# A two-layer attention and expert kernel: ScalarE's evictions of q and of k as four items between exponentials, and the first half's output product, statistics and gate pieces one tick forward

## The chip, the cores and the metric

One core of a Trainium2 chip. The time is the device time of one execution in microseconds (us), the median over runs. The profile is of one further execution.

## The reference, cut to what matters

Four sequences of 512 tokens, 128 features, 16 heads of 8. A causal attention with a modulated layer norm ahead of it, then, for each sequence, the two best of four experts, each a full encoder layer (unmasked attention, layer norm, feed-forward of 512, layer norm), weighted and added.

```python
mod = (_silu(L0_c) @ L0_wmod).reshape(L0_c.shape[0], 6, 1, -1)
sa, ca, ga, sb, cb, gb = (mod[:, i] for i in range(6))     # ga, gb bounded away from 0
h = _layernorm(x, axis=-1) * (1 + ca) + sa
x = x + ga * attn(h, Wq, bq, Wk, bk, Wv, bv, Wmix, bmix)   # causal, 16 heads
h = _layernorm(x, axis=-1) * (1 + cb) + sb
x = x + gb * moe(h, ...)
# moe: gate_logits = h.mean(axis=1) @ gate_w.T + gate_b; the 2 largest of 4, softmax weights;
# an expert: o = attention(h) @ ow.T + ob; x1 = ln(h + o); ff = relu(x1 @ l1w.T + l1b) @ l2w.T + l2b; ln(x1 + ff)
```

## The kernel before, in words

**Units and bodies.** There are twelve units of attention: 0 to 3 are the causal first half ("A"), one for each sequence, and 4 to 11 the experts' ("B"), two for each sequence. The program is a row of bodies, u = -2 to 12. Body u does the main attention of unit u, the row maxima of its second half and of unit u + 1 (`late`), the preparation of unit u + 2 up to q and k (`early`), and what follows attention for unit u - 1 (`post`). So bodies 0 to 3 have masked main steps, 4 to 11 unmasked ones; `early` is A in bodies -2 to 1 and B in 2 to 9; `post` is A in 1 to 4 and B in 5 to 12.

**Ticks, slots, items.** A body has 16 ticks (four groups of heads, four tiles of 128 keys) of four slots. The order on every engine comes from one walk over (body, tick, slot): first the slot's steps, then the items listed for that (tick, slot) in `ATTN_ITEMS`, `LATE_ITEMS`, `EARLY_ITEMS`, `POST_ITEMS` (equal places in the order early, late, attention, post). Each engine has its own branch for an item's name and passes over names it has none for. There is no planner: places are written by hand, and an engine works strictly in this order.

**Steps.** TensorE (`TENSOR_ORDER`): slot 0: T0; slot 1: T1, S0, S1, T2, P; slot 2: S2; slot 3: T3, S3.
- T (line 930, in masked bodies with a small masking product, line 933, behind it): scores of 128 keys by up to 512 queries in a ring of three banks `st_ps`; ScalarE's exponential (line 790) reads it. T number i waits until exponential i - 3 is done; the first T of a body waits for all before it and for the rows `off0`, which SyncE puts into `qstk`.
- S (line 913): scores of 128 queries by the keys, in a shared bank; VectorE takes the row maximum (line 1160 masked, line 1163 unmasked).
- P (line 956): the four heads' products with v of the tick before, once all its exponentials are done.

Masked T and exponential are 512, 384, 256 and 128 wide in the ticks 0 to 3 of a group of four, masked S 128 to 512. Unmasked they are all 512.

**Shared banks.** Four banks of PSUM (`shared`) go round in the order of use: each S and each item with a product takes the next. TensorE waits, ahead of a user's first matmul, until the user four places before is evicted: for an S the semaphore `max_done`, for an item `act_free` (ScalarE) or `dve_free` (VectorE), counted in the order in which each engine evicts (`by_act`, `by_dve`). In a body with early B the users around q are q (6,0), S0, S1 (6,1), S2 (6,2), S3 (6,3), k (7,0) and so on; with early A they are q (9,1), off3 (9,1), S2, S3 (9,3), S0, S1 (10,1), S2, k (10,2), S3 (10,3), then h2T (11,0) where there is a post A.

**q and k.** TensorE makes q = Wq h (line 996, two instructions of 512 columns in fp32), then k. ScalarE reads the bank twice in one item: into `q_f` in fp32 (line 829) and into `q_parts` in bf16 (line 833; waiting until the scratch stores of the unit before are out), and frees the bank. GpSimd subtracts the two (line 693), ScalarE rounds the rest (`q2`, line 837), GpSimd subtracts again (line 697); SyncE stores the three parts to a scratch tensor (`scrq`, `scrk`) and reads them back stacked (`stk0` to `stk3`).

**Post A** (a unit of the first half): O0, O1 (turned back to tokens), aT (turned to features; ScalarE), opA (the output product, 8 instructions, line 1000; VectorE multiplies, line 1206), x2 (adds, line 1210), st2, ag2 (layer-norm statistics, lines 1098, 1105), nm2 and no2 (GpSimd: the inverse root and four normalising instructions), h2 (GpSimd, three instructions), h2T (four transposes; ScalarE evicts with its accumulator on, line 853; SyncE stores x2, h2 and h2_T), gsum (VectorE), gate (a product with `h_sum_b`, line 1069; VectorE: logits, their maximum, the difference `lsh`, line 1228; ScalarE: `lexp`, line 857, which waits for `lsh`), rank, pick, sel (VectorE, 5, 5 and 4 small instructions). SyncE reads the chosen experts' numbers for the B loads of the next body.

**Other items named later**: off0 to off3 (GpSimd's split of the maxima `mx0` to `mx3` turned by TensorE, line 965; ScalarE copies, line 809; SyncE puts them into `qstk`, line 480), v (product (4,0), ScalarE's eviction), hT and x1T (transposes of normalised rows), vp (GpSimd puts v in place).

Of the kernel before, what the change touches and what calls it, by code (L numbers as in the profile page):

```python
# [28 lines left out]
ACT = mybir.ActivationFunctionType  # L29
# [27 lines left out]
def kind(u):  # L57
# [23 lines left out]
        (0, 1, "loadA"), (2, 3, "ln1s"), (3, 1, "ln1a"), (4, 0, "nm1"), (5, 2, "no1"), (8, 0, "hT-"), (8, 0, "hT"), (9, 1, "q"),  # L81
        (10, 2, "k"), (11, 2, "q2"), (12, 2, "scrq"), (12, 2, "k2"), (13, 2, "scrk"),
    ],
    "B": [
        (2, 0, "loadB"), (6, 0, "q"), (7, 0, "k"), (8, 2, "q2"), (9, 2, "k2"),
# [6 lines left out]
        (3, 2, "aT-"), (3, 2, "aT"), (5, 1, "opA-"), (5, 1, "opA"), (5, 3, "x2"),  # L92
        (6, 1, "st2"), (6, 2, "ag2"), (6, 2, "nm2"), (8, 0, "no2"), (9, 0, "h2"), (11, 0, "h2T-"), (11, 0, "h2T"), (12, 0, "gsum"),
        (13, 0, "gate"), (13, 2, "rank"), (14, 0, "pick"), (14, 2, "sel"),
# [63 lines left out]
class Shared:  # L158
# [3 lines left out]
    def __init__(self):  # L162
# [9 lines left out]
        def item(b, name):  # L172
            nonlocal last
            what = name.rstrip("-")
            if what not in MISC:
                return
            if what in ONE_PIECE or name != what:
                assert last is None, (last, name)
                self.users.append((b.u, what))
                last = (b.u, what)  # L180
            assert last == (b.u, what), (last, name)
            if name == what:
                last = None
                self.full.append((b.u, what))
                (self.by_act if what in BY_ACT else self.by_dve).append((b.u, what))
# [16 lines left out]
def adaln_kernel(nc, x, w_attn, cols_attn, row_attn, w_exp, rows_exp, gate_wT, gate_b, cT, wmod, out):  # L202
    ctx = ExitStack()
    with ctx:
# [111 lines left out]
        def bank(b, name):  # L316
            return shared[:, use.bank((b.u, name)), :]
# [455 lines left out]
        def _(act):  # L773
# [29 lines left out]
            def full(b, name):  # L803
                act.wait_ge(misc_full, use.n_full[b.u, name])
# [7 lines left out]
            def item(b, name):  # L812
# [10 lines left out]
                elif name in ("q", "k"):  # L823
                    v = u + 2
                    full(b, name)
                    col = 0 if name == "q" else 1
                    bias = cols_a[:, col:col + 1] if v < NA else w_in[:, v % 2, 3 * D + col:3 * D + col + 1]
                    whole, parts = (q_f, q_parts) if name == "q" else (k_f, k_parts)
                    nc.scalar.activation(whole[:, :], bank(b, name), ACT.Identity, bias=bias)
# [3 lines left out]
                    nc.scalar.activation(parts[:, 0, :], bank(b, name), ACT.Identity, bias=bias).then_inc(act_free, 1)  # L833
# [525 lines left out]
```

## Time and profile before

| | us |
|---|---|
| three runs | 736.14, 736.57, 744.15 |
| median | 736.57 |
| the profiled execution | 735.43 |
| its span, first to last instruction | 733.7 |

Busy in the span: TensorE 678.2 us (92%), VectorE 522.0 (71%), ScalarE 470.1 (64%), GpSimd 288.9 (39%). Mean granted clock of TensorE 0.972. The exponentials are the costliest line of ScalarE (768, 372.8 us), the unmasked maxima of VectorE (512, 327.9), T, S and P of TensorE (259.5, 247.3, 185.0).

How to read it: busy time of a matmul is modelled and holds its latency, so two that follow each other closely overlap in the records; the distance of their starts is what the engine spends on the first. A time in brackets behind a row is the engine's idle time just before it, with what ended it. The stretches: up to 48 us the loads and bodies -2 and -1, bodies 0 to 3 start at about 48, 93, 141 and 187 us, body 4 at 234, bodies 5 to 11 at 288 to 648 in steps of 60, the last post work from 701 on.

### The profile page before, as it was taken

How to read it: one execution, taken by the hardware profiler on the slowest of the kernel's cores; microseconds unless marked ns; L12 is line 12 of the kernel's file. 1: busy time of each engine (PE TensorE's matmuls, PEld its weight loads, DVE VectorE, ACT ScalarE, POOL GpSimd, SP SyncE). 2: the span in 40 equal slices, each digit the busy share in tenths (PEclk: the TensorE clock that was granted, in tenths of full speed). 3: DMA queues.
4: the chain of work that ended last, by engine and by line, in shares of the span. 5: the costliest groups of instructions: out<-in, count | busy, mean ns of one | idle time of the engine just before them, and what ended most of it. 6: DMA issues, size and time to landing. Idle time of an engine off the chain costs nothing.

```text
span 733.7 us, 12885 instructions
## 1 busy us (share of the span) xinstructions
PE 678.2 (92%) x4184; PEld 286.4 (39%) x4184; DVE 522.0 (71%) x1438; ACT 470.1 (64%) x994; POOL 288.9 (39%) x643
## 2 busy tenths in 40 slices
PE   5499998899999999999999999999999999999975
PEld 2134354454443432434334334344343433433433
DVE  3467676787789889867877876886787787686133
ACT  3137666667676687685786677677668666667721
POOL 5233336235161161182262454426418235045252
PEclk9659999999999999999999999999999999999997
DMA  2762452827427246342415425215343341140010
GB/s 79 189 204 65 134 138 64 238 57 222 120 75 222 60 126 178 98 124 76 142 35 162 144 65 164 88 60 163 78 133 98 99 121 34 34 122 14 2 54 16
DMA packets 81787, 78.76 MB, mean 107 GB/s; under 512 B 6580, under 2 KB 78388, under 8 KB 81720
## 3 DMA queue, kind: packets, MB, share of 16 engines
q1 hardware_dynamic: 81720, 77.93, 37.1%
q8 instruction: 34, 0.56, 0.3%
q14 instruction: 33, 0.27, 0.1%
HBM read 44.81 MB, written 32.52 MB: 105 GB/s over the span
## 4 chain that ended last, share of the span: by engine, by line
PE 76%; DVE 6%; ACT 6%; POOL 4%; issue 4%; DMA 2%; SPq 1%; POOLq 0%; DVEq 0%; ACTq 0%
PE pv_ps L956 21%; PE shared L913 18%; PE st_ps L930 17%; PE shared L996 7%; PE shared L1007 4%; ACT probs L790 3%; PE shared L1000 3%; PE shared L990 2%; PE shared L984 2%; DVE masked L1160 1%; DVE neg_max L1163 1%; PE st_ps L933 1%; DMA k_scratch<-k_parts 1%; PE shared L965 1%; ACT att_u L801 1%
## 5 line engine op out<-in xcount | busy, mean ns | idle before, releaser
L790 ACT ACTIVATE probs<-st_ps 128x512 f32<-128x512 f32 (+3 forms) x768 | 372.8, 546 | 147.6 <-PE st_ps L930 99.9
L1163 DVE TENSOR_REDUCE neg_max<-shared 128x1 f32<-128x512 f32 x512 | 327.9, 683 | 77.6 <-PE shared L913 73.0
L930 PE MATMUL st_ps<-qstk,kstk 75*128 75x512 bf16 (+3 forms) x768 | 259.5, 356 | 12.6 <-ACT probs L790 11.3
L913 PE MATMUL shared<-kstk,qstk 72*128 72x512 bf16 (+3 forms) x768 | 247.3, 362 | 9.4 <-DVE neg_max L1160 3.8
L956 PE MATMUL pv_ps<-probs,vpad 128*32 128x512 f32 (+3 forms) x1536 | 185.0, 554 | 0.7 <-ACT probs L790 0.7
L1160 DVE CUSTOM_DVE_ANT_0 masked<-shared,mask_q 128x128 bf16<-128x128 f32 (+3 forms) x256 | 113.3, 487 | 46.2 <-PE shared L913 45.1
L913 PEld LDWEIGHTS shared<-kstk,qstk 72*128 72x128 bf16 x768 | 73.5, 99 | 175.0 <-DVE neg_max L1163 70.9
L930 PEld LDWEIGHTS st_ps<-qstk,kstk 75*128 75x128 bf16 x768 | 74.7, 98 | 84.5 <-ACT probs L790 34.7
L632 POOL CAST max_parts<-neg_max 128x16 bf16<-128x16 f32 x48 | 9.5, 198 | 144.0 <-DVE neg_max L1163 84.9
L933 PE MATMUL st_ps<-mask_k,id_b 128*128 128x128 bf16 x256 | 55.4, 222 | 0.0
L956 PEld LDWEIGHTS pv_ps<-probs,vpad 128*32 128x32 f32 x1536 | 30.3, 108 | 63.8 <-ACT probs L790 34.0
L643 POOL TENSOR_SCALAR var_e<-mv 128x4 f32<-128x4 f32 x22 | 5.0, 228 | 123.0 <-DVE mv L1105 122.9
L996 PE MATMUL shared<-x_T,w_post 128*128 128x512 f32 x64 | 34.6, 631 | 0.9 <-ACT x_T L860 0.9
L1007 PE MATMUL shared<-w_post,hid 128*128 128x128 f32 x256 | 34.2, 278 | 0.8 <-ACT hid L865 0.8
L1007 PEld LDWEIGHTS shared<-w_post,hid 128*128 128x128 f32 x256 | 32.5, 192 | 5.2 <-issue 1.7
L720 POOL TENSOR_TENSOR x_pre<-h_post,rows_post 128x512 f32<-128x512 f32 x8 | 10.2, 1271 | 60.6 <-DMA x_post<-out_x 38.2
L1272 DVE TENSOR_TENSOR t<-shared,x 128x128 f32<-128x128 f32 x32 | 9.2, 288 | 31.3 <-PE shared L1007 31.3
L865 ACT ACTIVATE hid<-shared,w_post 128x512 f32<-128x512 f32 x32 | 22.2, 695 | 13.1 <-PE shared L996 13.1
L933 PEld LDWEIGHTS st_ps<-mask_k,id_b 128*128 128x128 bf16 x256 | 25.6, 100 | 11.4 <-issue 2.2
L693 POOL TENSOR_TENSOR q_r<-q_f,q_parts 128x512 f32<-128x512 f32 x11 | 12.7, 1157 | 36.5 <-ACT q_parts L833 36.5
L644 POOL TENSOR_TENSOR rstd<-var_e,minus_half 128x4 f32<-128x4 f32 x22 | 22.8, 1039 | 1.8
L801 ACT ACTIVATE att_u<-pv_ps 128x512 f32<-128x512 f32 x24 | 14.3, 598 | 12.3 <-PE pv_ps L956 12.2
(156 smaller groups left out, 629.6 us busy)
## 6 DMA issues: line engine op xcount, KB each, us to landing
qstk<-q_scratch SPq DMA_DIRECT2D x48, 288.0 KB
kstk<-k_scratch SPq DMA_DIRECT2D x48, 288.0 KB
q_scratch<-q_parts SPq DMA_DIRECT2D x33, 384.0 KB, 3.4
k_scratch<-k_parts SPq DMA_DIRECT2D x33, 384.0 KB, 4.4
w_post<-in_w_exp SPq DMA_DIRECT2D x8, 579.5 KB, 4.7
rows_post<-in_rows_exp SPq DMA_DIRECT2D x8, 384.0 KB, 3.5
w_in<-in_w_exp SPq DMA_DIRECT2D x8, 193.0 KB, 3.9
q_scratch<-q_parts SPq DMA_DIRECT2D x6, 192.0 KB, 4.4
```

The lines of the kernel that those rows point to most:

```text
L644: c.link(pool_tt(rstd0[:, i, :], var_e[:, i, :], minus_half[:, :], ALU.pow))
L790: nc.scalar.activation(probs[:, tick % PBUF, slot, lo:S], st_ps[:, (NJ * tick + slot) % RING, lo:S], ACT.Exp, scale=SCALE).then_inc(exp_do ...
L865: nc.scalar.activation(hid[:, c, :], bank(b, name), ACT.Relu, bias=w_post[:, W_POST - 3 - FC + c:W_POST - 3 - FC + c + 1]).then_inc(act_fr ...
L913: nc.tensor.matmul(dst[:, 0:keys], qstk[0:KROWS, h, t * P:(t + 1) * P], kstk[0:KROWS, h, 0:keys], start=True, stop=True).then_inc(s_full, 1)
L930: ins = nc.tensor.matmul(st_ps[:, i % RING, lo:S], kstk[0:KALL, h, key * P:(key + 1) * P], qstk[0:KALL, h, lo:S], start=True, stop=(b.step ...
L933: ins = nc.tensor.matmul(st_ps[:, i % RING, lo:lo + P], id_b[:, :], mask_k[:, :], start=False, stop=True)
L956: ins = nc.tensor.matmul(pv_ps[32 * j:32 * j + 32, lo:S], vpad[:, key, g, j, :], probs[:, s % PBUF, j, lo:S], start=(key == 0 and g % 2 == 0),
L996: nc.tensor.matmul(bank(b, name), w, src, start=True, stop=True).then_inc(misc_full, 1)
L1000: return lambda t, dst: nc.tensor.matmul(dst, src[:, t * P:(t + 1) * P], w, start=True, stop=True)
L1007: ins = nc.tensor.matmul(bank(b, name)[:, 0:D], hid[:, c, t * P:(t + 1) * P], w_post[:, i:i + D], start=(c == 0), stop=(c == FC - 1))
L1160: ins = v.tensor_tensor_reduce(masked[:, n % BANKS, 0:keys], scores, mask_q[:, S - keys:S], -1.0, -MASKED, ALU.add, ALU.min, found)
L1163: ins = v.tensor_reduce(found, scores, AX.X, ALU.max, negate=True)
```

## The change

q and k are still made at the same places by TensorE. ScalarE's two evictions become items of their own: `qf` and `qp` at (9,2), (9,3) and `kf`, `kp` at (10,3), (11,0) for early A; (6,1), (6,2) and (7,1), (7,2) for early B. `act_free` is counted at the place of `qp` and `kp`. In post A everything from opA to sel goes one tick forward, and some a slot or more than that: opA (5,1) to (4,1), x2 (5,3) to (4,3), st2 (6,1) to (5,0), ag2 (6,2) to (5,2), nm2 (6,2) to (5,3), no2 (8,0) to (7,3), h2 (9,0) to (8,3), h2T (11,0) to (10,0), gsum (12,0) to (11,0), gate (13,0) to (12,0), rank (13,2) to (12,2), pick (14,0) to (13,0), sel (14,2) to (13,3). No instruction is added or removed.

```diff
--- before.py
+++ after.py
@@ -78,20 +78,20 @@
 ]
 EARLY_ITEMS = {
     "A": [
-        (0, 1, "loadA"), (2, 3, "ln1s"), (3, 1, "ln1a"), (4, 0, "nm1"), (5, 2, "no1"), (8, 0, "hT-"), (8, 0, "hT"), (9, 1, "q"),
-        (10, 2, "k"), (11, 2, "q2"), (12, 2, "scrq"), (12, 2, "k2"), (13, 2, "scrk"),
+        (0, 1, "loadA"), (2, 3, "ln1s"), (3, 1, "ln1a"), (4, 0, "nm1"), (5, 2, "no1"), (8, 0, "hT-"), (8, 0, "hT"), (9, 1, "q"), (9, 2, "qf"), (9, 3, "qp"),
+        (10, 2, "k"), (10, 3, "kf"), (11, 0, "kp"), (11, 2, "q2"), (12, 2, "scrq"), (12, 2, "k2"), (13, 2, "scrk"),
     ],
     "B": [
-        (2, 0, "loadB"), (6, 0, "q"), (7, 0, "k"), (8, 2, "q2"), (9, 2, "k2"),
+        (2, 0, "loadB"), (6, 0, "q"), (6, 1, "qf"), (6, 2, "qp"), (7, 0, "k"), (7, 1, "kf"), (7, 2, "kp"), (8, 2, "q2"), (9, 2, "k2"),
         (10, 0, "scrq"), (11, 0, "scrk"),
     ],
 }
 POST_ITEMS = {
     "A": [
         (0, 1, "loadPA"), (1, 1, "O0-"), (1, 1, "O0"), (2, 1, "O1-"), (2, 1, "O1"), (2, 3, "preA"),
-        (3, 2, "aT-"), (3, 2, "aT"), (5, 1, "opA-"), (5, 1, "opA"), (5, 3, "x2"),
-        (6, 1, "st2"), (6, 2, "ag2"), (6, 2, "nm2"), (8, 0, "no2"), (9, 0, "h2"), (11, 0, "h2T-"), (11, 0, "h2T"), (12, 0, "gsum"),
-        (13, 0, "gate"), (13, 2, "rank"), (14, 0, "pick"), (14, 2, "sel"),
+        (3, 2, "aT-"), (3, 2, "aT"), (4, 1, "opA-"), (4, 1, "opA"), (4, 3, "x2"),
+        (5, 0, "st2"), (5, 2, "ag2"), (5, 3, "nm2"), (7, 3, "no2"), (8, 3, "h2"), (10, 0, "h2T-"), (10, 0, "h2T"), (11, 0, "gsum"),
+        (12, 0, "gate"), (12, 2, "rank"), (13, 0, "pick"), (13, 3, "sel"),
     ],
     "B": [
         (0, 2, "loadW"), (1, 0, "loadPB"), (1, 0, "store"), (1, 1, "O0-"), (1, 1, "O0"), (2, 1, "O1-"), (2, 1, "O1"),
@@ -172,6 +172,8 @@
         def item(b, name):
             nonlocal last
             what = name.rstrip("-")
+            if name in ("qp", "kp"):
+                self.by_act.append((b.u, name[0]))
             if what not in MISC:
                 return
             if what in ONE_PIECE or name != what:
@@ -182,7 +184,8 @@
             if name == what:
                 last = None
                 self.full.append((b.u, what))
-                (self.by_act if what in BY_ACT else self.by_dve).append((b.u, what))
+                if what not in ("q", "k"):
+                    (self.by_act if what in BY_ACT else self.by_dve).append((b.u, what))
 
         walk(slot_step, item)
         self.place = {user: i for i, user in enumerate(self.users)}
@@ -820,17 +823,21 @@
                     full(b, name)
                     nc.scalar.activation(hT_of(v), bank(b, name), ACT.Identity, bias=mod_cols[:, 0, v:v + 1],
                                          scale=mod_cols[:, 1, v:v + 1]).then_inc(act_free, 1)
-                elif name in ("q", "k"):
+                elif name in ("qf", "kf", "qp", "kp"):
                     v = u + 2
-                    full(b, name)
-                    col = 0 if name == "q" else 1
+                    product = name[0]
+                    col = 0 if product == "q" else 1
                     bias = cols_a[:, col:col + 1] if v < NA else w_in[:, v % 2, 3 * D + col:3 * D + col + 1]
-                    whole, parts = (q_f, q_parts) if name == "q" else (k_f, k_parts)
-                    nc.scalar.activation(whole[:, :], bank(b, name), ACT.Identity, bias=bias)
+                    if name[1] == "f":
+                        full(b, product)
+                        whole = q_f if product == "q" else k_f
+                        nc.scalar.activation(whole[:, :], bank(b, product), ACT.Identity, bias=bias)
+                        return
+                    parts = q_parts if product == "q" else k_parts
                     if v == 1:
                         act.wait_ge(first_out, LOADS["scr"] * DMA)
                     wait(act, scr_out, v * LOADS["scr"] * DMA)
-                    nc.scalar.activation(parts[:, 0, :], bank(b, name), ACT.Identity, bias=bias).then_inc(act_free, 1)
+                    nc.scalar.activation(parts[:, 0, :], bank(b, product), ACT.Identity, bias=bias).then_inc(act_free, 1)
                 elif name in ("q2", "k2"):
                     rest, parts = (q_r, q_parts) if name == "q2" else (k_r, k_parts)
                     act.wait_ge(rest_ready[name[0]], u + 3)
```

## Rows read from the trace of the kernel before

A line of "..." stands between rows that don't follow each other.

**Rows 1.** The page, parts 1 and 2: TensorE's busy time, and the granted clock.

```profile
PE 678.2 (92%) x4184; PEld 286.4 (39%) x4184; DVE 522.0 (71%) x1438; ACT 470.1 (64%) x994; POOL 288.9 (39%) x643
...
PEclk9659999999999999999999999999999999999997
```

**Rows 2.** Windows: us, busy per engine, granted clock, DMA share, GB/s.

```profile
48.00:93.00 45.00, 42.23 (x334) 19.67 (x333) 30.43 (x141) 29.78 (x77) 12.95 (x35) 0.92 0.42 117
...
93.00:141.00 48.00, 44.02 (x370) 22.00 (x367) 34.72 (x165) 31.23 (x83) 21.60 (x51) 1.00 0.48 135
...
348.00:408.00 60.00, 59.38 (x338) 23.80 (x337) 45.87 (x90) 42.70 (x83) 26.14 (x56) 1.00 0.35 105
```

**Rows 3.** Timeline, body 6, ticks 6 and 7: start, us, engine, line, what.

```profile
369.84 0.38 PE L930 MATMUL st_ps<-qstk,kstk 75*128 75x512 bf16 x1
...
372.25 0.38 PE L913 MATMUL shared<-kstk,qstk 72*128 72x512 bf16 x1
...
375.95 0.38 PE L913 MATMUL shared<-kstk,qstk 72*128 72x512 bf16 x1
...
370.04 0.69 ACT L829 ACTIVATE q_f<-shared,w_in 128x512 f32<-128x512 f32 x1 [0.21 <-PE shared L996]
...
370.63 0.68 ACT L833 ACTIVATE q_parts<-shared,w_in 128x512 bf16<-128x512 f32 x1
...
371.20 1.08 ACT L790 ACTIVATE probs<-st_ps 128x512 f32<-128x512 f32 x2
```

**Rows 4.** Timeline, body 1, around its q: TensorE, then ScalarE.

```profile
122.09 0.24 PE L965 MATMUL shared<-id_b,max_parts 128*48 128x128 bf16 x1
...
124.05 0.28 PE L930 MATMUL st_ps<-qstk,kstk 75*128 75x256 bf16 x1 [1.00 <-ACT probs L790]
...
124.23 0.49 PE L913 MATMUL shared<-kstk,qstk 72*128 72x384 bf16 x2
...
122.20 0.69 ACT L829 ACTIVATE q_f<-shared,cols_a 128x512 f32<-128x512 f32 x1 [1.77 <-PE shared L996]
```

**Rows 5.** Timeline, body 1, ticks 6 and 7: VectorE's statistics, and TensorE.

```profile
113.19 0.87 DVE L1098 BATCH_NORM_STATS2 stats<-x 128x6 f32<-128x128 f32 x4
...
114.44 0.38 DVE L1105 BATCH_NORM_AGGREGATE mv<-stats 128x2 f32<-128x6 f32 x4
...
114.58 0.39 PE L913 MATMUL shared<-kstk,qstk 72*128 72x512 bf16 x1 [0.18 <-DVE neg_max L1160]
...
115.33 0.39 PE L913 MATMUL shared<-kstk,qstk 72*128 72x512 bf16 x1 [0.24 <-DVE neg_max L1160]
```

**Rows 6.** Timeline, body 2, ticks 10 and 11: TensorE, then ScalarE.

```profile
171.37 0.28 PE L930 MATMUL st_ps<-qstk,kstk 75*128 75x256 bf16 x1 [0.23 <-ACT probs L790]
...
173.06 0.60 PE L984 MATMUL shared<-id_f,h_n 128*128 128x128 f32 x4
...
172.97 0.56 ACT L790 ACTIVATE probs<-st_ps 128x256 f32<-128x256 f32 x2 [0.84 <-PE st_ps L933]
```

**Rows 7.** Timeline, TensorE, end of body 2 and first T of body 3.

```profile
185.46 0.39 PE L913 MATMUL shared<-kstk,qstk 72*128 72x512 bf16 x1 [0.22 <-DVE neg_max L1160]
...
186.39 0.39 PE L930 MATMUL st_ps<-qstk,kstk 75*128 75x512 bf16 x1 [0.54 <-DMA qstk<-off_rows]
```

**Rows 8.** Timeline, SyncE, body 2: DMA issues.

```profile
173.14 3.23 SPq L493 DMA_DIRECT2D k_scratch<-k_parts  x3
...
181.27 0.81 SPq L480 DMA_DIRECT2D qstk<-off_rows  x1
```

**Rows 9.** Timeline, body 2, ticks 12 and 13: VectorE, TensorE, ScalarE.

```profile
176.48 0.28 DVE L1160 CUSTOM_DVE_ANT_0 masked<-shared,mask_q 128x128 bf16<-128x128 f32 x1
...
177.19 0.33 PE L930 MATMUL st_ps<-qstk,kstk 75*128 75x384 bf16 x1
...
179.68 0.21 ACT L857 ACTIVATE lexp<-lsh 128x4 f32<-128x4 f32 x1 [1.23 <-DVE lsh L1228]
```

**Rows 10.** Timeline, TensorE, body 10, tick 8.

```profile
615.93 0.66 PE L984 MATMUL shared<-id_f,x_n 128*128 128x128 f32 x4 [1.00 <-POOL x_n L662]
```

## The prediction, made before the changed kernel was run

> A word on names. T is a product of line 930 (scores with keys on the partitions, which an exponential reads), S one of line 913 (scores from which VectorE takes row maxima), P the eight instructions of line 956. "Body 6, (6,3)" is tick 6, slot 3 of body 6. A wait is measured from one start to the next, less the usual distance of such a pair, so it is a little longer than the idle time a row prints.
>
> **What bounds the kernel now.** First the page: TensorE is busy 92% of the span, no other engine over 71%, and the granted clock is full but for both ends [rows 1]. Then the windows. A steady body (5 to 9, unmasked, 60 us each) has TensorE at 59.38 of 60.00 us, while body 1, masked, has 44.02 of 48.00 with VectorE at 34.72 [rows 2]. So the first bodies hold waits that could go, and the steady bodies hold nearly none: there a change can win little and can lose whatever it makes TensorE wait. Third the timeline, for who holds TensorE at the edited places.
>
> **The q and k evictions in the steady bodies.** Each product (0.86 us of TensorE) is read twice by ScalarE, 0.59 us and then 0.57 us to the next start [rows 3] (370.04, 370.63, 371.20). Before, both run at once when the product is full, and that is before the T of slot 1 is out: q_f starts at 370.04, that T starts at 369.84 and lasts 0.38, so ScalarE uses time in which it has no exponential to do. After, q_f stands behind the exponential of slot 1 and q_parts behind that of slot 2. Worked out: T ends 370.22, exponential at 370.26, 0.48 later (two take 1.08, one 0.60) q_f at 370.74, exponential of slot 2 at 371.33, q_parts at 371.81 with 0.68 of its own: the bank is free at 372.49, not 371.31. Who wants it? Shared banks go round by four, and the fourth user behind q is the S of slot 3, which starts now at 372.25 [rows 3]. With 0.06 us from an eviction's end to the start of the matmul that waits for it (as at 124.05 in rows 4, behind an exponential that ends at 123.99) it starts at 372.55: +0.30 us. The same for k: exponential 0.30 later than now at 374.27, k_f 374.75, exponential 375.34, k_parts 375.82 to 376.50, S at 376.56 against 375.95 [rows 3], so +0.61 for both. Nothing stands behind it that waits now and could take this up: TensorE runs without a gap through these two ticks. Six bodies (4 to 9) have this pattern: **+3.7 us**. From below the cost is 0 (if TensorE had slack that the rows don't show); from above the whole delay of the bank, 1.18 us for each of 12 products, 14 us. I take 0.30, since the start of that S in the rows is a bound from both sides.
>
> **The same in bodies 2 and 3** (masked, exponentials 256 and 128 wide). The chain is the same with shorter exponentials (0.27 and 0.15 us apart); q_parts ends 0.7 us later and the S of slot 3 starts 0.35 later, for k 0.25: +0.6 each.
>
> **In bodies 0 and 1** q is made at (9,1). Now ScalarE waits 1.77 us for the product, evicts it twice, copies off3, and only then does two exponentials, so the T of (10,1) starts at 124.05 with 1.00 us idle ahead of it [rows 4]. This is the wait that the change removes: off3's copy can start at 122.36 (its matmul starts 122.09), the exponential at 122.51, and T is free at about 123.1. But the S behind it is the fourth user behind q: q_parts now ends at 122.51 + 0.37 + 0.58 + 0.37 + 0.68 = 124.5, and that S starts 124.23 today. In body 0 this is +0.35 at q; at k, where the exponential is no longer behind both evictions, 0.5 comes back: 0. In body 1 the transposes of h2T come in just there, at (10,0), and take q's bank themselves: they wait until 124.58, ahead of T. With their 0.44 us taken from tick 11, TensorE is 0.2 behind at (11,1) and 0.5 behind at (11,2), where k's bank is wanted: **+0.5**.
>
> **The first half one tick forward: what it removes.** In body 1 VectorE does the statistics in tick 6 (113.19, 114.44) and falls behind, and TensorE waits for maxima at 114.58, 115.33 and once more at 117.16, 1.0 us in all [rows 5]. Put in tick 5, where VectorE idles over 2 us behind the opA product, they cost nothing: -1.0 in body 1 (between 0 and -1.2). In bodies 2 to 4 the q and k products give VectorE room in these ticks and TensorE waits for nothing: 0. The opA product only moves (8 instructions, 0.9 us, now right behind v); VectorE's eviction of it is wanted 2 us later, and x_pre is ready 4 us before: 0, up to +0.3 a body if ScalarE runs dry.
>
> h2T at (10,0): 0.44 us of TensorE and 0.76 of ScalarE. In body 2 TensorE waits before the T at 171.37 for an exponential, and the transposes at 173.06 fit into that wait [rows 6]; ScalarE has an idle stretch of 0.84 us behind. -0.4, -0.25, -0.3 in bodies 2, 3, 4; if ScalarE's 0.76 showed, +0.4 each.
>
> Gate pieces: VectorE's pick and sel (1.5 us in tick 14) leave the ticks with the widest maxima, and gate and rank (1.4 us) go to tick 12, where VectorE idles a microsecond. TensorE's waits for maxima in ticks 14 and 15 [rows 7] (its first row is one of three such in body 2) are 1.4 us in body 1, 1.8 in body 2, 1.9 in body 3, 0.5 in body 4. In body 1 I take -1.2. In body 3 the S are all unmasked and VectorE itself is full, so only its idle time of 0.6 can be filled: -0.5. Body 4: -0.3. In body 2 nothing comes out: its last T waits for the DMA of off0 (186.39 [rows 7]), whose issue at 181.27 closes a run of SyncE that begins at 173.14 and has no gap [rows 8]. The change moves the three stores of h2T ahead of the three of k in that run, which has the same length, so off0 leaves no earlier; q's shift of 0.6 less a small gap moves it out: **body 2 is +0.4** whatever TensorE wins before.
>
> **What it adds: a wait of ScalarE.** lexp waits for lsh, three VectorE steps behind the first maximum of its tick. Now it stands at (13,0) and ScalarE idles 1.23 us there with little lost [rows 9]. At (12,0) lsh is ready about 0.96 us behind the first maximum of tick 12 (176.48 in body 2): 177.45. Behind lexp stand the exponentials of tick 12, all 512 wide, of which slot 1 would start at 177.6, not 176.36. The T of (13,0), 177.19 now [rows 9], needs it: 178.26; the following T's come 0.6 late, as off0's own wait covers a part. Body 1 +0.8, body 3 +0.3, body 4 +0.1 (body 2's is covered by its DMA). Bounds: 0, and the whole 1.25 in each.
>
> **The other queues that things move past.** On GpSimd nm2 (seven short instructions, 2.8 us) now stands ahead of q's subtraction in bodies 2 to 4, with k's, mx3 and no2 queued behind; its statistics come over a tick earlier, so that queue ends no later than now: 0. The subtractions for q and k wait about 1.2 us longer for the later evictions; in steady bodies GpSimd is busy with x_n until 375.97 in any case, in bodies 0 and 1 what is behind (q's last part, mx0, off0) moves with ScalarE by about 0.3, inside the terms above. SyncE's stores of q and k wait for later steps of the same split and not for the eviction alone: 0.
>
> **Sum** against the profiled execution: bodies 4 to 9 +3.66; body 1: 0.5 - 1.0 - 1.2 + 0.8 = -0.9; body 2 +0.4; body 3: 0.6 - 0.25 - 0.5 + 0.3 = +0.15; body 4 besides its 0.61: -0.3 - 0.3 + 0.1 = -0.5; body 0, the prologue (no exponentials there to stand between) and bodies 10 to 12 (no q, k) 0. That is +2.8 us on a span of 733.7, with 1.7 around it in an execution of 735.43, so about 738.2. The three runs' median is 1.1 above that execution; on it, and a little towards no change, since the gains are the vaguer terms, I say **739.0**.
>
> The Trainium skill has a rule that speaks against such a change. This trace grants 1.00 through all bodies from 93 us on, with TensorE waits of 4 us in body 1 [rows 1, 2], so short waits did not lower the clock here. The page "TensorE: Matmul & The Clock Gate" (A second HAM failure mode: psum-queue depth-cycling) says that small idle gaps between groups of matmuls that cycle through banks can make the clock swing between its two levels; by that rule the new bank waits would cost speed beside their length, and the last rival is its time here.
>
> **Rivals.** (a) Only the removed waits count: no S waits for q or k. For it: ScalarE is busy 64%, and the 1.00 us idle at 124.05 is real. Against: the start at 372.25. Then bodies 0 and 1 win their T waits (1.95 and 1.45), body 1 the 2.2 of VectorE, body 3 about 0.8: -6.4, 730 us. (b) ScalarE's wait for the logits decides, slower: place (12,0) of bodies 1 to 4, price 1.25 us each in full instead of my 1.2 in sum, from the point where lsh is later than the second exponential of its tick. 736.6 + 2.8 + 3.8 = 743. For it: ScalarE has no spare time in tick 12; against: off0 waits there anyway. (c) The edits cancel, and where a gain appears in the steady bodies the next wait eats it: in body 10, which has no q and k, TensorE arrives earlier at x1T and idles 1.00 us for x_n [rows 10]. 736.6. (d) The clock: TensorE at the 0.92 of 48 to 93 us through tick 6 and 7 of six bodies, 6 x 7.4 x 0.08 = 3.5 us more: 742.5.
>
> **Chances.** Forecast 0.60, (a) 0.12, (b) 0.14, (c) 0.12, (d) 0.02. The forecast's own range is 736.5 to 741. The range for 8 in 10 takes in (c) and half of (a) and (b): 734.5 to 742.5. Faster by over 1% (under 729.2; 1% is about what a measurement of this kernel tells from nothing) 0.03, slower by over 1% (over 743.9) 0.05, within it 0.92.
>
> **What would show it.** Right: in a steady body q_f starts behind the exponential of slot 1, and the S of (6,3) and (7,3) has an idle time whose releaser is ScalarE's q_parts and k_parts, 0.3 us each; such a body is 60.5 to 60.6 us long, not 59.95. In body 1 no S waits for VectorE in tick 7; lexp idles ScalarE in tick 12 for about 1 us; the T that opens body 3 still waits for off_rows. Wrong: steady bodies of the old length (then (a)), or body 1 longer than now (then (b)), or a granted clock under 1.00 in the middle (then (d)).

## The result, and the profile after

The changed kernel takes 742.54 us (median of 14 runs, 739.05 to 744.87) where the kernel before takes 736.37 (14 runs, 734.69 to 744.15): ratio 1.006, interval 1.0035 to 1.0085. (The ratios, here and below, weigh all runs and are not those of the two medians; the medians are 6.2 us apart, the means 4.7.) That is slower, clear of the noise, and within 1% of no change, as forecast. But it is 3.5 us above the 739.0 of the forecast, outside the forecast's own range (736.5 to 741) and at the very edge of the wide one, which ended at 742.5. The profiled execution took 741.25 us with a span of 739.5, so 5.8 more than that of before, where the working had +2.8.

Runs of one kernel differ by steps of a few us, and each goes with the mean granted clock of the run (before: 735 us at 0.972, 741 at 0.963, in the runs beside the first experiments); where two kernels are set side by side below, their lowest times or their runs at one clock are taken beside the medians.

Lines of kernel.py are 3 to 7 higher after the change: T is L937, S L920, q_f L834, q_parts L840, the h2T transposes L991. The first T of a body cuts the span into bodies (timeline, TensorE, changed kernel):

```profile
47.31 0.63 PE L937 MATMUL st_ps<-qstk,kstk 75*128 75x512 bf16 x1
...
94.07 0.38 PE L937 MATMUL st_ps<-qstk,kstk 75*128 75x512 bf16 x1 [0.24 <-ACT probs L793]
...
142.88 0.38 PE L937 MATMUL st_ps<-qstk,kstk 75*128 75x512 bf16 x1 [0.24 <-ACT probs L793]
...
290.29 0.38 PE L937 MATMUL st_ps<-qstk,kstk 75*128 75x512 bf16 x1 [0.56 <-ACT probs L793]
...
593.22 0.38 PE L937 MATMUL st_ps<-qstk,kstk 75*128 75x512 bf16 x1 [0.56 <-ACT probs L793]
```

They open bodies 0, 1, 2, 5 and 10. Beside the same starts of before (47.3, 92.6, 140.4, 287.8, 587.6):

| body | length before | after | difference | forecast |
|---|---|---|---|---|
| 0 | 45.3 | 46.8 | +1.5 | 0 |
| 1 | 47.8 | 48.8 | +1.0 | -0.9 |
| 2 to 4 | 147.4 | 147.4 | 0.0 | +0.65 |
| 5 to 9 | 299.8 | 302.9 | +3.1 | +3.05 |

The 0.0 of bodies 2 to 4 is a sum of -0.4, +0.8 and -0.4, where the forecast had +0.4, +0.15 and +0.1.

**The steady bodies are as worked out.** Timeline, ScalarE and then TensorE, changed kernel, body 6, tick 6:

```profile
373.36 0.60 ACT L793 ACTIVATE probs<-st_ps 128x512 f32<-128x512 f32 x1 [0.43 <-PE st_ps L937]
373.85 0.68 ACT L834 ACTIVATE q_f<-shared,w_in 128x512 f32<-128x512 f32 x1
374.42 0.60 ACT L793 ACTIVATE probs<-st_ps 128x512 f32<-128x512 f32 x1
374.90 0.70 ACT L840 ACTIVATE q_parts<-shared,w_in 128x512 bf16<-128x512 f32 x1
...
372.94 0.38 PE L937 MATMUL st_ps<-qstk,kstk 75*128 75x512 bf16 x1
...
375.65 0.39 PE L920 MATMUL shared<-kstk,qstk 72*128 72x512 bf16 x1
```

The S starts 2.71 us behind that T; in [rows 3] it was 2.41 (372.25 less 369.84). The 0.30 is the forecast's. Its releaser, which the forecast wanted to see, is not printed, as the idle time is too short for the row: part of such a wait lies under the modelled end of the matmuls ahead of it, so waits are better read from start to start. What shows it here is that q_parts ends at 375.60 and the S starts 0.05 later; a run below lengthens the wait until the row names it. The two waits of a body, 0.62 us together, make the +3.1 of five bodies.

**Bodies 0 and 1 are not.** Windows of the kernel before, tick 10 of body 0 and of body 1 (columns as in [rows 2]):

```profile
76.00:78.00 2.00, 1.00 (x11) 0.58 (x8) 0.77 (x5) 2.00 (x7) 1.14 (x2) 1.00 0.00 0
78.00:80.00 2.00, 2.00 (x15) 0.68 (x13) 1.51 (x6) 0.60 (x2) 0.25 (x2) 1.00 0.03 6
...
122.00:124.00 2.00, 1.05 (x8) 0.56 (x7) 0.78 (x4) 1.80 (x5) 1.92 (x3) 1.00 0.00 0
124.00:126.00 2.00, 1.95 (x16) 0.99 (x17) 1.07 (x5) 1.28 (x4) 1.35 (x2) 1.00 0.30 81
```

and of the changed kernel:

```profile
76.00:78.00 2.00, 0.81 (x6) 0.42 (x6) 0.40 (x4) 2.00 (x5) 0.41 (x1) 1.00 0.03 6
78.00:80.00 2.00, 2.00 (x13) 0.58 (x12) 0.99 (x4) 0.43 (x2) 0.98 (x2) 0.52 0.00 0
80.00:82.00 2.00, 2.00 (x8) 0.76 (x7) 0.56 (x2) 0.06 (x1) 0.00 (x0) 0.63 0.00 0
82.00:84.00 2.00, 1.72 (x20) 0.77 (x19) 1.79 (x6) 2.00 (x7) 0.28 (x1) 1.00 0.00 0
124.00:126.00 2.00, 1.03 (x9) 0.85 (x10) 0.03 (x1) 1.46 (x4) 1.09 (x1) 0.97 0.65 183
126.00:128.00 2.00, 2.00 (x12) 0.47 (x11) 1.02 (x4) 1.05 (x4) 0.29 (x2) 0.50 0.61 206
128.00:130.00 2.00, 2.00 (x8) 0.99 (x8) 0.56 (x2) 0.04 (x1) 0.00 (x0) 0.68 0.03 11
130.00:132.00 2.00, 1.72 (x19) 0.78 (x18) 1.88 (x7) 2.00 (x7) 0.26 (x1) 1.00 0.01 4
```

The reader is to see the column of the granted clock. Before, TensorE is busy for 1.00 (76 to 78 us) and 1.05 (122 to 124) of 2 us and the clock stays 1.00. After, it is busy for 0.81 and 1.03, and then the clock is at 0.5, the lower of its two levels (1.2 in place of 2.4 GHz), for some 3.4 us. "Busy 2.00" with 8 matmuls in the window, where 15 ran before, is the same work made slow. The idle time ahead of it, longer than before, is the wait for q's bank (timeline, TensorE, changed kernel, the S of body 0 and the h2T transposes of body 1):

```profile
77.57 0.50 PE L920 MATMUL shared<-kstk,qstk 72*128 72x384 bf16 x2 [1.18 <-ACT q_parts L840]
...
124.97 0.63 PE L991 MATMUL shared<-id_f,h_n 128*128 128x128 f32 x4 [1.62 <-ACT q_parts L840]
```

Tick 10 grows from 4.25 to 6.20 us in body 0 and to 6.91 in body 1. The page's row of the clock, in slices of 18.5 us, has the same digits after as before and does not show it: such a fall must be looked for in windows.

### The profile page after: what moved, and what is told of

It reads as the page before. It is cut to its first block, busy times and chain, and to the rows that moved or that the text cites. A ratio compares the mean times of both kernels' runs of the same rounds, so it can differ in the third digit from the quotient of the medians.

```text
span 739.5 us, 12885 instructions
## 1 busy us (share of the span) xinstructions
PE 681.9 (92%) x4184; PEld 286.3 (39%) x4184; DVE 523.4 (71%) x1438; ACT 469.9 (64%) x994; POOL 288.6 (39%) x643
## 4 chain that ended last, share of the span: by engine, by line
PE 71%; ACT 11%; DVE 7%; POOL 4%; issue 3%; DMA 3%; SPq 1%; POOLq 0%; DVEq 0%; ACTq 0%
PE pv_ps L963 18%; PE shared L920 17%; PE st_ps L937 16%; PE shared L1003 7%; ACT probs L793 5%; PE shared L1014 4%; DVE neg_max L1170 3%; PE shared L1007 3%; PE shared L997 2%; PE shared L991 2%; PE st_ps L940 1%; DMA k_scratch<-k_parts 1%; ACT att_u L804 1%; ACT k_parts L840 1%; ACT k_f L834 1%
## 5 line engine op out<-in xcount | busy, mean ns | idle before, releaser
L793 ACT ACTIVATE probs<-st_ps 128x512 f32<-128x512 f32 (+3 forms) x768 | 377.3, 545 | 161.3 <-PE st_ps L937 104.6
L937 PE MATMUL st_ps<-qstk,kstk 75*128 75x512 bf16 (+3 forms) x768 | 259.4, 356 | 13.1 <-ACT probs L793 11.5
L920 PE MATMUL shared<-kstk,qstk 72*128 72x512 bf16 (+3 forms) x768 | 247.0, 363 | 10.5 <-ACT q_parts L840 2.6
L920 PEld LDWEIGHTS shared<-kstk,qstk 72*128 72x128 bf16 x768 | 73.3, 99 | 182.9 <-DVE neg_max L1170 75.0
L937 PEld LDWEIGHTS st_ps<-qstk,kstk 75*128 75x128 bf16 x768 | 74.7, 98 | 84.0 <-ACT probs L793 31.8
L1203 DVE RECIPROCAL recip<-shared 128x32 f32<-128x32 f32 x24 | 8.6, 357 | 19.1 <-PE shared L997 18.2
L991 PE MATMUL shared<-id_f,x_n 128*128 128x128 f32 x48 | 8.8, 315 | 14.2 <-POOL x_n L665 10.9
```

The costliest lines, as they stand in the source:

```text
L793: nc.scalar.activation(probs[:, tick % PBUF, slot, lo:S], st_ps[:, (NJ * tick + slot) % RING, lo:S], ACT.Exp, scale=SCALE).then_inc(exp_do ...
L920: nc.tensor.matmul(dst[:, 0:keys], qstk[0:KROWS, h, t * P:(t + 1) * P], kstk[0:KROWS, h, 0:keys], start=True, stop=True).then_inc(s_full, 1)
L937: ins = nc.tensor.matmul(st_ps[:, i % RING, lo:S], kstk[0:KALL, h, key * P:(key + 1) * P], qstk[0:KALL, h, lo:S], start=True, stop=(b.step ...
L991: return lambda t, dst: nc.tensor.transpose(dst, src[:, t, :], id_f[:, :])
```

## The experiments

**First experiments: undo one part each.**

`e1_split_only`: the first half's items back on the ticks of before.

```diff
-        (3, 2, "aT-"), (3, 2, "aT"), (4, 1, "opA-"), (4, 1, "opA"), (4, 3, "x2"),
+        (3, 2, "aT-"), (3, 2, "aT"), (5, 1, "opA-"), (5, 1, "opA"), (5, 3, "x2"),
...
```

> The q and k evictions split as in the change, the first half's steps on the ticks of before. Bank theory (q_parts and k_parts free their bank later, and the S four users on waits; in bodies 0 and 1 that idle time also lowers the granted clock): bodies 5 to 9 are 60.58 us long, body 0 is 46.8 us with a granted clock near 0.5 for some 4 us in tick 10, body 1 is longer than its 47.8 of before by over 1 us, since VectorE's waits in ticks 7, 14 and 15 are back. Total about 7 us over the kernel before: 743 to 744. Rival (ScalarE's early wait for the logits and the other steps of the shift cost the time): bodies 0 and 1 are at 45.3 and 47.8, the clock stays 1.00, total 740 or under.

Measured: 746.49 us (743.1 to 748.56), ratio 1.011 (1.005 to 1.016). Bodies 5 to 9 60.6 us, body 0 47.1, body 1 50.0, each of the latter with a fall of the clock in tick 10. The split alone makes both the bank waits and the falls; windows of this kernel (around each fall):

```profile
79.00:83.00 4.00, 4.00 (x19) 1.76 (x20) 1.55 (x7) 0.96 (x3) 0.73 (x2) 0.57 0.00 0
127.00:131.00 4.00, 4.00 (x19) 1.32 (x17) 1.52 (x6) 0.44 (x3) 0.95 (x2) 0.57 0.31 91
```

By the medians it costs 10 us, not 7: the shift that it leaves out was worth 4 of them, where the forecast's terms for it come to some 2.5. This kernel also gives the split's price in bodies 2, 3 and 4 by itself, as its clock stayed at 1.00 there: +0.3, +1.0 and +0.6 us over the kernel before (forecast 0.6 each).

`e2_shift_only`: the converse; both evictions stand at their product, in the A and the B items (the A items are shown).

```diff
-(9, 1, "q"), (9, 2, "qf"), (9, 3, "qp"),
-(10, 2, "k"), (10, 3, "kf"), (11, 0, "kp"),
+(9, 1, "q"), (9, 1, "qf"), (9, 1, "qp"),
+(10, 2, "k"), (10, 2, "kf"), (10, 2, "kp"),
...
```

> Both evictions of q and of k together right behind their product, as before; the first half one tick forward as in the change. Bank theory: bodies 5 to 9 back at 59.95 us, body 0 at 45.3 with clock 1.00, body 1 about 46.4 (its 47.8 less VectorE's waits of 1.0 and 1.2 us, plus 0.8 for the wait for the logits), body 2 unchanged for off0's DMA: total 1 to 3 us under the kernel before, about 734.5. Rival (the logits' wait and h2T's transposes decide): bodies 1 to 4 longer than before by a microsecond each, total 740 or more.

Measured: median 739.61 (734.19 to 743.58), ratio 1.0006 (0.997 to 1.004). Bodies 5 to 9 60.0 us, body 0 without a fall of the clock, as the bank theory had it. The total was missed by 5 us in the median: the profile has a new fall, in tick 13 of body 1 (and one in tick 1 of body 3), behind waits of TensorE that come from ScalarE's wait for the logits. Windows, then ScalarE's and TensorE's timeline:

```profile
130.00:134.00 4.00, 2.90 (x27) 1.20 (x25) 3.52 (x23) 2.83 (x8) 1.82 (x6) 1.00 0.93 253
134.00:138.00 4.00, 4.00 (x22) 1.61 (x20) 2.98 (x16) 2.12 (x7) 0.65 (x2) 0.57 0.97 334
```

```profile
131.47 0.20 ACT L864 ACTIVATE lexp<-lsh 128x4 f32<-128x4 f32 x1 [1.17 <-DVE lsh L1235]
...
132.22 0.34 PE L937 MATMUL st_ps<-qstk,kstk 75*128 75x384 bf16 x1 [0.71 <-ACT probs L793]
...
133.71 0.34 PE L937 MATMUL st_ps<-qstk,kstk 75*128 75x384 bf16 x1 [0.39 <-ACT probs L793]
```

`e4_a_paired` puts the A items alone at their product, as in the diff above; `e3_b_paired` the B items alone:

```diff
-(6, 0, "q"), (6, 1, "qf"), (6, 2, "qp"), (7, 0, "k"), (7, 1, "kf"), (7, 2, "kp"),
+(6, 0, "q"), (6, 0, "qf"), (6, 0, "qp"), (7, 0, "k"), (7, 0, "kf"), (7, 0, "kp"),
```

> The change, but with the split kept for the q and k of bodies 0 and 1 alone; from body 2 on both evictions run together. Bank theory: bodies 5 to 9 at 59.95, bodies 2 to 4 shorter than in the changed kernel by about 0.6 each, bodies 0 and 1 as in the changed kernel (46.8 and 48.8 us, clock near 0.5 in tick 10): total 4.9 us under the changed kernel, about 737. Rival (the steady bodies' 0.6 us are not the bank but ScalarE's or GpSimd's later work): they stay over 60.2.

> The change, but with both evictions together in bodies 0 and 1, and the split from body 2 on. Theory of the idle time that lowers the clock: body 0 is back at 45.3 us and its clock at 1.00, body 1 loses the stretch at 0.5 as well and comes to about 46.4; bodies 5 to 9 stay at 60.58: total about 4 us under the changed kernel, 737 to 738. Rival (the clock falls for the transposes of h2T in tick 10, or for something else that the shift does): body 1 still shows a granted clock near 0.5 behind tick 10 and stays at 48 us or more.

Measured: 737.64 us (735.47 to 740.92), ratio 0.999 (0.996 to 1.003), and 739.26 (737.99 to 747.29), ratio 1.0045 (1.0006 to 1.0084). The steady bodies are 60.0 in the first and 60.6 in the second, so their 0.6 us belongs to the B split. With A paired, body 0 is back at 45.3 and tick 10 at 4.25 (4.27 in body 1) with the clock at 1.00; body 1 is still 48.5, since the fall now comes in tick 13, as in the shift alone. The rival that tick 10 falls for h2T is out; my 46.4 for body 1 missed tick 13. With A split (`e3_b_paired`), the profiled execution kept the lower clock up to 66.7 us, and its tick 10 then shows no fall and lasts 4.62 and 5.33 us, with the same waits; it fell in tick 13 of body 1 and at the start of body 3 instead. So the wait makes the fall possible; it does not make it certain.

**Then the clock and the slot.** `e6_fill` tests the clock by itself: the change, and

```diff
+                if b.u in (0, 1) and (tick, slot) == (10, 0):
+                    i = NJ * tick + 1
+                    wait(pe, exp_done, b.u * NJ * TICKS + i - (RING - 1))
+                    key, h = tick % T, NJ * (tick // T) + 1
+                    for _i in range(6):
+                        nc.tensor.matmul(st_ps[:, i % RING, key * P:S], kstk[0:KALL, h, key * P:(key + 1) * P],
+                                         qstk[0:KALL, h, key * P:S], start=True, stop=True)
```

> The change, and in bodies 0 and 1 TensorE issues the product T of (10,1) six times more ahead of the real one, without its mask, in the idle time before the S or the h2T transposes that wait for q's bank (6 x 0.11 = 0.7 us of work; the real product then overwrites it, so nothing of the computation changes). Clock theory (the idle time of 1.2 to 1.6 us there is what lowers the granted clock): the clock stays 1.00 through tick 10 of bodies 0 and 1, tick 10 of body 0 is near 4.6 us in place of 6.20 and of body 1 near 5.3 in place of 6.91, total 1.5 to 3 us under the changed kernel, 739 to 741. Rival (the clock falls for something else, or the waits alone make the 6.20 and 6.91): both ticks keep their length or grow by the 0.7 us, total 742 or more.

Measured: 739.80 us (737.71 to 744.8), ratio 1.0034 (1.0006 to 1.0063), 2.7 us under the changed kernel. Tick 10 is 4.62 us in body 0 and 5.33 in body 1: 1.58 less in each, with twelve matmuls more. Timeline and windows of this kernel, body 0 (L954 is the added line):

```profile
76.33 0.83 PE L954 MATMUL st_ps<-qstk,kstk 75*128 75x256 bf16 x6
...
77.85 0.50 PE L920 MATMUL shared<-kstk,qstk 72*128 72x384 bf16 x2 [0.52 <-ACT q_parts L840]
```

```profile
76.00:78.00 2.00, 1.46 (x13) 0.90 (x11) 0.62 (x4) 2.00 (x6) 0.13 (x1) 1.00 0.03 6
78.00:80.00 2.00, 2.00 (x15) 0.82 (x14) 1.44 (x5) 0.71 (x3) 1.26 (x2) 1.00 0.00 0
80.00:82.00 2.00, 2.00 (x20) 0.93 (x18) 1.37 (x7) 1.37 (x4) 0.00 (x0) 1.00 0.00 0
```

The S waits for the same q_parts at the same distance, 1.87 us behind the T that opens the tick, and here the clock stays at 1.00. One profile alone could be luck, as `e3_b_paired` kept the clock with nothing filled in; but of the eight such ticks in the four profiled kernels with this wait unfilled, six fell, and 4 of the 12 timed runs here had a mean clock of 0.972 or more, where the changed kernel had none of 14. So the two falls hold 2 x 1.58 = 3.2 us of the change's 5.8.

Taking them away did not win all of that. Body 1 is 48.8 us long as in the changed kernel, since it now falls in tick 13, as in the runs with paired A items:

```profile
133.00:138.00 5.00, 4.62 (x28) 1.82 (x30) 3.59 (x18) 3.00 (x10) 1.40 (x2) 0.66 1.05 350
```

The span is 1.8 us shorter.

`e5_one_slot_sooner`: every eviction of q and k one exponential sooner than in the change.

```diff
-(9, 1, "q"), (9, 2, "qf"), (9, 3, "qp"),
+(9, 1, "q"), (9, 1, "qf"), (9, 2, "qp"),
...
-(6, 0, "q"), (6, 1, "qf"), (6, 2, "qp"), (7, 0, "k"), (7, 1, "kf"), (7, 2, "kp"),
+(6, 0, "q"), (6, 0, "qf"), (6, 1, "qp"), (7, 0, "k"), (7, 0, "kf"), (7, 1, "kp"),
```

> The change with every eviction of q and k one exponential sooner: q_f and k_f right behind their product, q_parts and k_parts behind one exponential. Bank theory: in the steady bodies q_parts ends near 371.8 on the clock of rows 3, 0.45 before the S that takes its bank starts at 372.25, so no S waits and bodies 5 to 9 are 59.95 us long. In body 0 q_parts ends about 0.4 us sooner than in the change, and the T of (10,1) does not wait behind it: tick 10 without a fall of the clock about 4.0 us; total 736 to 738. Rival (it is the split itself, by ScalarE's two interruptions or GpSimd's later subtraction, that costs a steady body 0.6 us): bodies 5 to 9 stay over 60.3 and the total over 740.

Measured: 734.13 us (731.65 to 740.39), ratio 0.9943 (0.9918 to 0.9969): 2 us under the kernel before and 8 under the changed one, and under my range of 736 to 738. (Its profiled execution is the longest of its runs, 740.39 us, with the lower clock up to 67 us and from 190 to 197.) Timeline of this kernel, body 6, ScalarE and TensorE:

```profile
375.69 0.69 ACT L840 ACTIVATE q_parts<-shared,w_in 128x512 bf16<-128x512 f32 x1
...
374.42 0.38 PE L937 MATMUL st_ps<-qstk,kstk 75*128 75x512 bf16 x1
...
376.83 0.38 PE L920 MATMUL shared<-kstk,qstk 72*128 72x512 bf16 x1
```

T to S is 2.41 us as in [rows 3]; q_parts ends at 376.38, 0.45 ahead of the S, and the body is 60.0 us with the evictions still split by an exponential. The split as such costs nothing; only the slot of its second half does. In body 0, ticks 10 and 11 are 4.13 and 2.23 us, where before had 4.25 and 2.81; tick 10 of body 1 is 4.80, without a fall.

`e7_gate_back` and `e8_stats_only` take the shift apart, with both evictions at their product. The first moves the gate pieces back:

```diff
-        (12, 0, "gate"), (12, 2, "rank"), (13, 0, "pick"), (13, 3, "sel"),
+        (13, 0, "gate"), (13, 2, "rank"), (14, 0, "pick"), (14, 2, "sel"),
```

the second also no2, h2, h2T and gsum (to (8, 0), (9, 0), (11, 0), (12, 0)).

> Evictions of q and k together as before; the shift as in the change but for the gate pieces, which go back to ticks 13 and 14. If ScalarE's wait for the logits in tick 12, and TensorE's idle time behind it, is what lowered the clock in tick 13 of body 1 and tick 1 of body 3 in the run with the shift alone: clock 1.00 through bodies 0 to 4, body 1 about 46.8 us (47.8 less VectorE's 1.0), bodies 2 to 4 at or under the lengths of before; total 735 or under. Rival (h2T in tick 10 makes the idle time): body 1 still shows a stretch near 0.5 and is over 48 us.

> The kernel before with one part of the change: the output product, its residual and statistics (opA, x2, st2, ag2, nm2) one tick forward, all else as before. By the forecast's term: body 1 loses VectorE's waits of tick 6 and 7, 1.0 us, 46.8 in place of 47.8; bodies 2 to 4 unchanged within 0.2 each; total 1 us under the kernel before, 735 to 736. Rival (the time that VectorE wins in tick 6 is waited for elsewhere, at q's eviction in tick 9 or at the maxima of ticks 14 and 15): body 1 stays at 47.5 or more.

Measured: 736.12 us (732.91 to 747.78), ratio 0.998 (0.994 to 1.001), and 735.21 (733.69 to 739.85), ratio 0.9966 (0.9937 to 0.9996). Body 1 is 46.6 us in both: the statistics win 1.2 us there (forecast 1.0), and tick 13 of body 1 keeps the clock. Over all profiles, it fell in that tick in five of the seven kernels with the gate pieces' shift and in none of the six without, so this fall goes with that shift. But the profile of `e7_gate_back` has a long fall elsewhere (185 to 199 us, the start of body 3, behind the wait for off0's DMA), so my "clock 1.00 through bodies 0 to 4" is wrong, and that of `e8_stats_only` one in tick 9 of body 2, where its instructions are those of the kernel before, which kept the clock; it cost 1.0 us. `e7_gate_back` beside the kernel before gives h2T's term: ticks 10 and 11 together lose 0.44, 0.26 and 0.39 us in bodies 2, 3 and 4 (forecast 0.4, 0.25, 0.3). Tick 13 gives 0.30 and 0.33 of it back in bodies 2 and 3, which the forecast did not have; `e8_stats_only`, without h2T's shift, has no such loss.

**Last, the two best parts together and apart.**

`e9_sooner_gate_back`: the evictions of `e5_one_slot_sooner` with the gate pieces of `e7_gate_back`.

> The evictions of q and k one exponential sooner than in the change, as in the run before it, and the gate pieces back in ticks 13 and 14; output product, statistics and h2T stay one tick forward. If the gate pieces' shift wins nothing (VectorE's relief in ticks 14 and 15 is paid back by ScalarE's wait for the logits) and only adds idle time in tick 12 and 13, this is 0 to 1 us under the run with the sooner evictions and the whole shift: steady bodies 59.95, body 1 near 46.0, lowest times near 731.5, median 732 to 734. Rival (the gate pieces' shift carries part of that run's gain): 1 to 2 us over it, median 735 to 736.

Measured: 737.52 us (732.68 to 741.38), ratio 1.0008 (0.998 to 1.0035). The expectation is refuted: with the gate pieces' shift (`e5_one_slot_sooner`) the lowest time is 731.65, without it 732.68. Tick by tick, the shift costs 0.07 us in ticks 12 to 15 of body 1, where I had put a gain of 1.2 and a price of 0.8; it wins 0.8 us in ticks 0 and 1 of body 2 and 0.5 in those of body 4, where I had put nothing. The median is 3.4 us apart, more than that: 9 of these 12 runs had a mean clock of 0.968 or less. This profiled execution had no fall of the clock from 56 us to the end of body 11, and a span of 731.0.

`e10_b_later`, in the change's B items:

```diff
-(6, 2, "qp"), (7, 0, "k"), (7, 1, "kf"), (7, 2, "kp"),
+(6, 3, "qp"), (7, 0, "k"), (7, 1, "kf"), (7, 3, "kp"),
```

> The change, with q_parts and k_parts of bodies 2 to 9 yet one exponential later, behind that of slot 3 (6,3) and (7,3). Bank theory: that exponential starts near 372.5 on the clock of rows 3 and q_parts 0.48 later at 373.0, so it ends at 373.7 and the S of slot 3 waits until then, 1.4 us for q and as much for k in place of 0.31: bodies 5 to 9 are 62.2 to 63 us long, total 12 to 18 us over the changed kernel, 755 to 760. Open is whether idle time of 1.3 us lowers the granted clock in these bodies too, as it does in tick 10 of bodies 0 and 1: if so, stretches near 0.5 stand in them and they are 64 us or more. Rival (the S waits for something that q_parts only accompanies): bodies stay near 60.6.

Measured: 759.12 us (757.16 to 765.42), ratio 1.029 (1.025 to 1.033). Bodies 5 and 6 are 62.8 us long: +2.9 over those of before, two waits of 1.44. Windows of body 6 and of a part of body 7, and the S that waits for q's bank in body 6, of this kernel:

```profile
362.60:425.40 62.80, 59.66 (x336) 23.63 (x337) 46.01 (x90) 42.88 (x83) 26.13 (x56) 1.00 0.33 100
...
456.00:462.00 6.00, 5.54 (x23) 2.04 (x24) 2.87 (x5) 3.56 (x7) 4.88 (x8) 0.72 0.38 98
```

```profile
388.49 0.39 PE L920 MATMUL shared<-kstk,qstk 72*128 72x512 bf16 x1 [1.27 <-ACT q_parts L840]
```

(k's wait has the same size, 5.1 us later.) The bank's price goes on one to one with the time of the eviction. As to the open point: bodies 5, 6 and 9 kept the clock, bodies 7 and 8 fell once each, with the same instructions and the same waits. (Only four runs, of which the profiled one is the longest.)

`e11_sooner_no_shift`: the sooner evictions, with the first half's items of before.

> The evictions of q and k one exponential sooner than in the change, and nothing of the shift. If the sooner evictions win by themselves the T wait at (10,1): body 0 at 44.4 to 44.8 (its 45.3 less the 0.8 that ticks 10 to 13 of body 0 lost in the run with both), body 1 at 47.0 to 47.4, steady bodies 59.95; total about 1.5 us under the kernel before, 734 to 735. Rival (the gain of the combined run is the shift's): bodies 0 and 1 at 45.3 and 47.8, total 736.

Measured: 735.83 us (735.03 to 739.16), ratio 0.999 (0.997 to 1.001). Bodies 0 and 1 are 45.0 and 47.7 us. Ticks 10 to 12 of body 0 win 0.7 us and tick 13 gives 0.1 back, less than the 0.8 that I had put on these four ticks; in body 1 the whole is 0.1, as tick 11 gives 0.2 back. Both bodies are longer than expected and the total is the rival's. The sooner evictions alone are worth little; they win beside the shift, in all 2 us. This profile too has a fall in tick 9 of body 2.

## Why the prediction was right and where it was wrong

- **The q and k term of the steady bodies** (+0.30 and +0.31 each): right in mechanism, place and size; the sooner and the later eviction move it to 0 and to 1.44. In bodies 2 and 3 the split cost 0.3 and 1.0, where I had 0.6 each.
- **Bodies 0 and 1, q and k.** The step that failed: I gave 0 and +0.5, from waits alone, at a clock of 1.00. By waits alone they were nearly right: in the run with the filled wait, ticks 10 to 13 of body 0 are +0.2 over before, and ticks 10 and 11 of body 1 +0.6. But each wait also dropped the granted clock, at 1.58 us each, and that was not a term of the sum. The sum fell 3.0 us short of the profiled difference (2.8 against 5.8); the two falls are 3.2. (In body 1 the gate pieces' shift would have stood ready with a fall of its own, in tick 13, also without a term.) I had read from [rows 1, 2] that waits of 4 us in all did not lower the clock; the total of a body says nothing about one stretch in it, and bodies 0 and 1 already had the stretches busy for 1.00 and 1.05 of 2 us, with the wait of [rows 4] in the second. I added idle time exactly there.
- **Rival (d)** named this mechanism, with the Trainium skill's "TensorE: Matmul & The Clock Gate" (A second HAM failure mode: psum-queue depth-cycling) beside it. I gave it 0.02 and put it in the steady bodies; it was in the masked bodies, and came on top of the forecast instead of in its place. That its 742.5 is the measured median is luck; its price also took for a level of the clock the 0.92 of 48 to 93 us, which is the mean of a stretch at 0.5 up to some 55 us and at 1.00 behind it. By the section's rule idle between groups of matmuls makes the clock swing and costs beyond the gap; the changed kernel agrees (1.58 us a fall over the same tick at full clock); the steady bodies, with waits of 0.3 us one after the other, kept 1.00.
- **Statistics** -1.0 in body 1: measured -1.2. **h2T** -0.95 in bodies 2 to 4: measured -1.1 in the ticks that I had looked at, but tick 13 of bodies 2 and 3 gives 0.6 back, for a cause that no run here shows.
- **Gate pieces and the logits' wait.** ScalarE does wait in tick 12 (0.88 us in body 1 after the change), and this term was too small: beside `e9_sooner_gate_back`, tick 12 of `e5_one_slot_sooner`, which differs in the gate pieces alone, is 0.90, 1.20, 1.10 and 0.15 us longer in bodies 1 to 4, where I had 0.8, nothing, 0.3 and 0.1, and rival (b) 1.25 in each. Ticks 13 to 15 win most of it back, and ticks 0 and 1 of bodies 2 and 4 win the rest. So the net, -0.8 without body 2, came out at -1.0 by the lowest times of these two kernels: the size is near by luck, and the place is wrong. Rival (b) was near on the wait in bodies 1 to 3 and wrong on the total, though its 743 lies near the measured median: the gate pieces' shift does not make the kernel slower at full clock. The wait's part in the fall of tick 13 neither it nor I had seen.
- **Body 2's cap:** the T that opens body 3 waits for off_rows, as in [rows 7], and longer: 1.03 us idle against 0.54. The opening ticks of body 2 itself were 0.8 us shorter, so body 2 was -0.4, not +0.4.
- **Rivals (a) and (c)** fall with the S's wait for q_parts.

With the 3.2 us taken off, the profiled execution is +2.6 against the working's +2.8. Part of that closeness is luck: bodies 2 to 4 came out 0.65 under their sum, each by errors of 0.5 to 0.8 that partly cancel, and body 1 without its fall 0.3 over its own.

Why one execution falls at a place and the next does not, with the same instructions, stays open. So does the rest of the difference between medians, with it: the share of runs at a mean clock of 0.972 or more was 12 of 23 for the kernel before beside the last experiments, 8 of 12 for the sooner evictions alone, 3 of 12 for `e9_sooner_gate_back` and 2 of 12 for `e5_one_slot_sooner`, the two kernels with the lowest times. At a mean clock of 0.972 these two take 732.8 and 731.7 us, where the kernel before takes about 735: more than their medians show.

## What to carry to other kernels

An eviction that moves behind other work has a price that can be read ahead: find who takes its bank next and when it starts; up to that start the move is free, behind it it costs one to one. Then look in short windows, not in the page's slices, for the places where TensorE already waits: idle time added there was followed here by a lower clock in six of eight cases, at 1.58 us beside the wait itself, while work put in its place cost nothing (ticks of 4.62 and 5.33 us, as where the clock held by itself). Split a change by its items before judging it: here one slot made the difference between 6 us lost and 2 us won.

## What the runs showed of the hardware

- In tick 10 the granted clock fell for about 3.4 us, behind 1.2 to 1.6 us of idle time, and that cost the tick 1.58 us; with the wait filled (busy 1.46 of 2 us in place of 0.81) it kept 1.00. At the start of body 3, falls of 6.8 us (two kernels) and 13.7 us (`e7_gate_back`) were seen as well.
- The same idle time did not always do it: in `e10_b_later`, with waits of 1.44 us, the clock stayed in body 6 and fell in body 7.
- The lower clock at the start of the bodies ended near 55 us in most profiles and near 67 in two (the kernels with the B items paired and with the sooner evictions). In the first of them bodies 0 and 1 then kept 1.00 in tick 10 with the change's waits. Windows of the kernel with the sooner evictions:

```profile
55.00:67.00 12.00, 12.00 (x65) 6.12 (x63) 6.78 (x32) 5.07 (x13) 2.54 (x9) 0.50 0.18 50
67.00:69.00 2.00, 2.00 (x22) 1.15 (x21) 0.97 (x7) 1.53 (x5) 1.72 (x6) 0.93 0.00 0
```
